# A two-layer decoder on one core: the second layer's attention of the latents is rewritten as one unrolled stream over its eight heads

## The edit

The loop over the heads becomes one Python loop over all 472 tiles, unrolled on TensorE, ScalarE and VectorE. The context is loaded, and its mean and variance are taken, during the first mixture; the constants are loaded and the scales computed during the LSTM step. Rows of the context are normalised, transposed and split between the tiles of head one. The weights of all heads are folded ahead of the first head, the query projection into the key weights as well, so that the queries come from `latents` in one matmul per group. The outputs carry their denominator in column 129. The bound on the scores takes only the sum of squares, and the branch is taken if that exceeds 40²/256. The latents' two layer norms become one. In both mixtures the copy of `picks` moves from ahead of the tiles to behind the fourth. The exact search waits for one more step in the first cross attention.

```diff
 def mixture(nc, kept, ps, a, layer):
+            @block.gpsimd
+            def _(pool):
+                if not layer:
+                    pool.wait_ge(s_w_down, 3 * 16)
+                    ctx = a["ctx_1024"][0]
+                    for n, (lo, hi) in enumerate(z_parts):
+                        rows = ctx[lo * P:hi * P, :] if n < 2 else ctx[LAST:LC, :]
+                        pool.dma_start(z[:, lo:hi, :], rows.rearrange("(t p) c -> p t c", p=P)).then_inc(s_rows[n], 16)
...
-                act.wait_ge(s_picks, 16)
-                nc.scalar.activation(picks[:, :, :], picks_in[:, :, :], ACT.Copy).then_inc(s_picks_kept, 1)
...
+                    if i == 3:
+                        act.wait_ge(s_picks, 16)
+                        nc.scalar.activation(picks[:, :, :], picks_in[:, :, :], ACT.Copy).then_inc(s_picks_kept, 1)
...
+                def context(lo, hi):
...
+                    for t in range(lo, hi):
+                        nc.vector.bn_stats(z_stats[:, t, :], z[:, t, :]).then_inc(s_z_stats, 1)
+                    for t in range(lo, hi):
+                        dve.wait_ge(s_z_stats, lo + hi)
+                        nc.vector.bn_aggr(z_moments[:, t, :], z_stats[:, t, :]).then_inc(s_z_stats, 1)
...
                     product(i)
+                    context(5 * (i - LAG), 5 * (i - LAG + 1))
                 for i in range(NH - LAG, NH):
                     weigh(i)
+                    context(5 * (NH - LAG) + 3 * (i - NH + LAG), 5 * (NH - LAG) + 3 * (i - NH + LAG + 1))
...
 def latent_attention(nc, kept, ps, a):
...
+                def fold(h, s):
+                    k, before = h % 2, h // 2 * 4 + s
+                    pe.wait_ge(s_folded[k], before)
+                    folded = late["folded"][k]
+                    if s in (0, 2):
+                        w = w_k if s == 0 else w_v
+                        last = nc.tensor.matmul(ps[:, k, 0:2 * P], w[:, h * P:(h + 1) * P], late["mix"], start=True, stop=True)
...
+                def query(h, g):
...
+                    for c in range(2):
+                        last = nc.tensor.matmul(ps[:, region(h, g) + c, :], r_of[:, h, g * P:(g + 1) * P], latents[:, c * HALF:(c + 1) * HALF],
+                                                start=True, stop=True)
...
-                with pe.Fori(1, H1 - 1) as h:
-                    head(h)
-                head(H1 - 1, after=False)
...
+                for h in range(2, H1, 2):
+                    for s in range(4):
+                        fold(h, s)
+                        fold(h + 1, s)
+                check(0)
+                for n in range(ALL + 2):
+                    h, t = divmod(n, NZ)
+                    if n < ALL:
                         scores(h, t)
+                    if n >= 2:
+                        weigh(*divmod(n - 2, NZ))
...
+                    if h == 0 and t >= 2 and t % 2 == 0 and t // 2 + 1 < NI:
+                        turn_context(t // 2 + 1)
+                    if h and t in OUTPUTS:
+                        outputs(h - 1, OUTPUTS.index(t))
+                    if h + 1 < H1:
+                        late_by = min(h, 1)
+                        for g in range(2):
+                            if t == QUERY_AT[late_by][g]:
+                                query(h + 1, g)
+                            if t == SQUARE_AT[late_by][g]:
+                                square_sums(h + 1, g)
+                        if t == EXACT_AT[late_by]:
+                            check(h + 1)
...
                 def check(h):
+                    bits = nc.vector.value_load(bound[0:1, 0:1].bitcast(I32))
+                    with dve.If(bits > LIMIT_BITS):
+                        exact(h)
```

More of the change, by code:

```diff
@@ L1120, in weigh @@
                     nc.vector.tensor_tensor(hidden[i % NB][:, :], hidden[i % NB][:, :], turned, ALU.mult).then_inc(s_hidden, 1)
+                def context(lo, hi):
+                    if layer:
+                        return
+                    lo, hi = min(lo, NK), min(hi, NK)
+                    for n, (first, end) in enumerate(z_parts):
+                        if lo <= first < hi:
+                            dve.wait_ge(s_rows[n], 16)
+                    for t in range(lo, hi):
[3 more added lines that the diff above has]
+                        nc.vector.bn_aggr(z_moments[:, t, :], z_stats[:, t, :]).then_inc(s_z_stats, 1)
                 step(nc.vector.memset(zero[:, :], 0.0), s_zero, wait=False)
@@ new lines, in latent_attention @@
+    OUTPUTS = (3, 6)
+    QUERY_AT = [(34, 40), (12, 20)]
+    SQUARE_AT = [(38, 44), (16, 24)]
+    BOUND_AT, EXACT_AT = (47, 27), (50, 31)
+    x, ident = kept["x"], kept["ident"]
+    late = latent_constants(kept)
+    z, z_low, u, squares = kept["z"], kept["z_low"], [kept["u_media"], kept["u_latents"]], kept["squares"]
+    rounded, whole_ring = [pair[0] for pair in kept["ring"]], [pair[1] for pair in kept["ring"]]
+    exps, high, low = whole_ring[0:2], rounded[2:4], rounded[4:6]
+    w_q, w_k, w_v, w_o = whole_ring[0:4]
@@ new lines, in latent_attention, with region, pair, exact_counts @@
+    with ExitStack() as stack:
+        m = Memory(nc, stack, "hed")
+        z_high = m.sb("z_rows_high", [P, NZ, P], F32R)
+        z_rows = [z_high, z_low]
+        z_cols = [m.sb(f"z_cols_{n}", [P, NZ * P], F32R) for n in ("high", "low")]
+        latents = m.sb("latents", [P, T])
+        r_of = m.sb("r_of", [P, H1, 2 * P + 2])
+        w2 = m.sb("w2", [P, H1, 2, P + 1])
+        r = [[[m.sb(f"r{k}_{g}_{part}", [P, T], F32R) for part in ("high", "low")] for g in ("media", "latents")] for k in range(2)]
+        ones = m.sb("ones", [P, P], F32R)
+        peak, bound, minus, inverse = m.sb("peak", [P, 2]), m.sb("bound", [P, 1]), m.sb("minus", [P, 2]), m.sb("inverse", [P, 2, 2])
+        fresh = m.sb("fresh", [P, 1])
+        row_max, chunk_max = m.sb("row_max", [P, NT]), m.sb("chunk_max", [P, NT])
+        s_fresh, s_vec, s_var, s_root, s_rows, s_set, s_bias = (m.sem(n) for n in (
+            "fresh_loaded", "vector_step", "variance", "root", "latent_rows", "set", "output_bias"))
+        s_z, s_z_turned, s_rows_high, s_rows_low, s_cols_high, s_cols_low, s_masked = (m.sem(n) for n in (
+            "z", "z_turned", "rows_high", "rows_low", "columns_high", "columns_low", "rows_masked"))
+        s_turned, s_lat_a, s_lat_v, s_lcols_high, s_lcols_low, s_lrows_high, s_lrows_low = (m.sem(n) for n in (
+            "latents_turned", "latents_scalar", "latents_vector", "latent_columns_high", "latent_columns_low", "latent_rows_high", "latent_rows_low"))
+        s_fold, s_folded = ([m.sem(f"{n}{k}") for k in range(2)] for n in ("fold", "folded"))
+        s_r, s_r_high, s_r_low, s_sq, s_sq_sum, s_peak, s_bound = (m.sem(n) for n in (
+            "r", "r_high", "r_low", "squares", "square_sums", "peaks", "bound"))
+        s_score, s_exp, s_high, s_low, s_weighted = (m.sem(n) for n in ("scores", "exps", "exps_high", "exps_low", "weighted"))
+        s_u_media, s_u_latents, s_u_end, s_y, s_inv, s_added = (m.sem(n) for n in (
+            "u_media", "u_latents", "u_latents_end", "outputs", "inverse", "added"))
+        x_pe, x_dve = ([m.sem(f"exact_{n}{h}") for h in range(H1)] for n in ("tensor", "vector"))
+        def region(h, g):
+            return 4 if h == 0 and g == 0 else 6
+        def pair(first):
+            return bank[:, first * HALF:(first + 2) * HALF]
+        def exact_counts(h, i):
+            staged = max(i - 2, 0) if h == 0 else 0
+            return i * NT + staged, 1 + i * (NT + 1) + 5 * staged
@@ L1506, in _ @@
             def _(sp):
[L1507 to L1514 removed]
+                sp.dma_start(fresh[:, :], a["fresh"]).then_inc(s_fresh, 16)
+                sp.wait_ge(s_fresh, 16)
@@ new lines, in square_sums, with check @@
+                def square_sums(h, g):
+                    pe.wait_ge(s_sq, 2 * h + g + 1)
+                    pe.wait_ge(s_r_low, 2 * h + g + 1)
+                    for c in range(2):
+                        last = nc.tensor.matmul(ps[:, region(h, g) + c, :], ones[:, :], squares[:, c * HALF:(c + 1) * HALF], start=True, stop=True)
+                    last.then_inc(s_sq_sum, 1)
+                def check(h):
+                    pe.wait_ge(s_bound, h + 1)
+                    bits = nc.tensor.value_load(bound[0:1, 0:1].bitcast(I32))
+                    with pe.If(bits > LIMIT_BITS):
+                        exact(h)
@@ L1540, in weigh @@
+                    if h == 0:
+                        if t < NM:
+                            pe.wait_ge(s_rows_low, t // U0 + 1)
+                            if t == NM - 1:
+                                pe.wait_ge(s_masked, 2)
+                        else:
+                            pe.wait_ge(s_lrows_low, 1)
+                    pe.wait_ge(s_low, n + 1)
                     first, last_tile = (0, NM - 1) if t < NM else (NM, NZ - 1)
                     for c in range(2):
-                        for n, (zp, e) in enumerate(((0, high), (0, low), (1, high))):
```

(199 more changed lines are left out.)

769 lines of the change are left out of this document (338 added, 431 removed).

## What the kernel has to compute

```python
# x: (1, 1024, 128); ctx_1024: (1, 6404, 128); latents = _layernorm(x)
xn = _layernorm(ctx, gamma_media, beta_media)
ln = _layernorm(latents, gamma_lat, beta_lat)
q = ln @ Wq + bq
kv = jnp.concatenate([xn, ln], axis=1) @ Wkv + bkv
k, v = jnp.split(kv, 2, axis=-1)
q, k, v = (to_heads(t) for t in (q, k, v))      # 8 heads of 128
sim = jnp.einsum('bhid,bhjd->bhij', q * 128 ** -0.5, k)
out = jnp.einsum('bhij,bhjd->bhid', softmax(sim), v)
x = x + merge_heads(out) @ Wo + bo
```

## Where the time went without the edit

| what | value |
| --- | --- |
| time, median of 3 runs | 2797.97 us (2794.25 to 2807.65) |
| profiled execution, own time | 2795.86 us |
| profiled execution, span | 2794.0 us |
| TensorE busy | 2457.2 us (88%) |
| ScalarE busy | 1991.7 us (71%) |
| VectorE busy | 1048.7 us (38%) |
| mean granted clock of TensorE | 0.943 |
| stretch 1060 to 1160 us: TensorE busy, granted clock | 36.3 us of 100, 0.57 |
| stretch 1160 to 2600 us: TensorE busy, granted clock | 1384.8 us of 1440, 0.98 |

### One profiled run, no edit

How to read it: one execution, slowest core, us unless ns; L and a number is a source line. 1 busy time by engine, 2 the same in 40 slices (tenths; PEclk the granted TensorE clock), 3 DMA queues, 4 the chain that set the end, 5 groups by cost and what they waited for, 6 DMA issues and landing times. The chain is left out here.

```text
span 2794.0 us, 33118 instructions
## 1 busy us (share of the span) xinstructions
PE 2457.2 (88%) x12882; PEld 1587.2 (57%) x12882; DVE 1048.7 (38%) x1569; ACT 1991.7 (71%) x1821; POOL 75.1 (3%) x85
## 2 busy tenths in 40 slices
PE   4848888888888793599999999998999999999979
PEld 3632222222222381278777777887777777778858
DVE  4850000000000256544454454444544545444454
ACT  1529999999999723478678576776786776777831
POOL 0510000000000001000000000000000000000000
PEclk8759999999999895699999999999999999999989
DMA  2100000000000102000000000000000000000010
GB/s 31 39 3 1 1 1 1 1 1 1 1 1 1 52 1 57 2 1 1 4 1 1 5 1 1 4 1 5 0 1 5 1 1 4 1 2 1 1 64 8
DMA packets 36631, 21.55 MB, mean 8 GB/s; under 512 B 14304, under 2 KB 33472, under 8 KB 36352
## 3 DMA queue, kind: packets, MB, share of 16 engines
q1 hardware_dynamic: 36480, 19.31, 2.7%
HBM read 18.78 MB, written 0.52 MB: 7 GB/s over the span
## 5 line engine op out<-in xcount | busy, mean ns | idle before, releaser
L1849 DVE TENSOR_TENSOR hed_exps_low<-hed_exps,hed_exps_high 128x1024 fp32r<-128x1024 f32 x472 | 587.0, 1244 | 775.5 <-ACT hed_exps_high L1667 775.3
L767 ACT ACTIVATE loop_exps<-ps 128x1536 f32<-128x1536 f32 x544 | 733.4, 1710 | 26.8 <-PE ps L693 26.8
L1662 ACT ACTIVATE hed_exps<-ps,hed_minus 128x1024 f32<-128x1024 f32 x472 | 527.5, 1117 | 214.0 <-PE ps L1530 213.8
L1667 ACT ACTIVATE hed_exps_high<-ps,hed_minus 128x1024 fp32r<-128x1024 f32 x472 | 527.8, 1118 | 117.9 <-PE ps L1543 117.1
L702 PE MATMUL ps<-loop_exps,ctx_values 128*9 128x512 f32 x3264 | 428.5, 597 | 0.3 <-ACT loop_exps L767 0.3
L1543 PE MATMUL ps<-hed_exps_high,lat_z_rows_high 128*128 128x512 f32 x944 | 372.4, 394 | 6.1 <-DVE hed_exps_low L1849 6.1
L1543 PE MATMUL ps<-hed_exps_low,lat_z_rows_high 128*128 128x512 f32 x944 | 376.3, 399 | 0.0
L1543 PE MATMUL ps<-hed_exps_high,lat_z_rows_low 128*128 128x512 f32 x944 | 374.4, 397 | 0.0
L693 PEld LDWEIGHTS ps<-loop_query_rows,ctx_key_rows 32*128 32x128 f32 x1632 | 102.8, 182 | 476.3 <-ACT loop_exps L767 460.0
L1530 PE MATMUL ps<-hed_r_media_high,lat_z_cols_high 128*128 128x512 f32 x816 | 339.4, 416 | 30.6 <-ACT hed_exps_high L1667 16.9
L693 PE MATMUL ps<-loop_query_rows,ctx_key_rows 32*128 32x512 f32 x1632 | 275.0, 498 | 81.7 <-ACT loop_exps L767 79.8
(11 more groups left out here) (332 smaller groups left out, 1939.6 us busy)
## 6 DMA issues: line engine op xcount, KB each, us to landing
ctxb_rows<-in_ctx SPq DMA_DIRECT2D x16, 192.0 KB, 2.4
mix_picks_in<-in_picks SPq DMA_DIRECT2D x1, 1024.0 KB, 9.9
mix_w_in<-in_mix_expert_gate SPq DMA_DIRECT2D x1, 768.0 KB, 5.9
mix_w_in<-in_mix_expert_up SPq DMA_DIRECT2D x1, 768.0 KB, 7.6
mix_w_in<-in_L_ffn_exp_gate SPq DMA_DIRECT2D x1, 704.0 KB, 4.8
mix_w_in<-in_L_ffn_exp_up SPq DMA_DIRECT2D x1, 704.0 KB, 6.4
mix_picks_in<-in_picks SPq DMA_DIRECT2D x1, 704.0 KB, 7.7
mix_w_down<-in_L_ffn_exp_down SPq DMA_DIRECT2D x1, 704.0 KB, 9.2
```

The lines of the kernel that those rows point to most:

```text
L767: nc.scalar.activation(exps[:, u % RING, :, :], ps[:, WIDE * (u % 2):WIDE * (u % 2) + WIDE, :], ACT.Exp).then_inc(s_exp, 1)
L1662: nc.scalar.activation(exps[t % 2][:, :], pair, ACT.Exp, bias=minus[:, 0:1]).then_inc(s_exp, 1)
L1667: nc.scalar.activation(high[t % 2][:, :], pair, ACT.Exp, bias=minus[:, 0:1]).then_inc(s_high, 1)
L1849: nc.vector.tensor_tensor(low[t % 2][:, :], exps[t % 2][:, :], high[t % 2][:, :].bitcast(F32), ALU.subtract).then_inc(s_low, 1)
```

## Expected

The prediction took TensorE to set the pace in the heads. Its terms, 70 (heads) + 45 (ahead of them) + 8 (close) - 15 (head one) - 5 (first mixture) = 103 us saved, gave 2692 us, range 2650 to 2755.

## On the chip

Faster: a run takes 6.9% less time than it did.

The changed kernel takes 2607.44 us, median of 4 runs (2605.32 to 2609.95), beside 2800.59 us before (4 runs); the ratio is 0.9308, 95% interval 0.9292 to 0.9324. It is 193 us faster, where 2692 us was predicted, with 2650 us as the lower end. The profiled execution has a span of 2606.5 us, 187.5 us less than before.

A forecast was written before the change was run, and what follows sets the result against it.

The forecast's parts named there:

- the forecast gave 10 us: Each head: removed small matmuls and less idle time on TensorE save about 10 us, 70 us for seven heads.
- 3 us of idle time: TensorE in each head: 3 us of idle time saved, with 3.7 us standing before the scores' first matmul.
- 2.1, 1.7 and 3.5 us per head: TensorE's removed matmuls per head: query projection 2.1 us, denominators 1.7 us, sums of ones and folds 3.5 us.
- 15 us back: Head one takes in the context's normalising: 45 transposes and VectorE's extra work lose about 15 us.
- 45 us forecast: Stretch ahead of the heads: of 97.6 us, an estimated 52 us remain, so 45 us are saved.
- 5 us were charged: First mixture: 51 statistics in VectorE's queue can wait for the context's load; 5 us lost, moved picks copy already offset.
- The close of the last head: End of the last head: its shorter close gives perhaps 8 us.
- The feared exact search: Any head: new bound may pass 40, so exact search runs; about 200 us per head, ending near 2895 us.

## Afterwards

### Why the prediction named the right places and half the gain

The direction held, and so did the mechanism in the heads: TensorE sets the pace there, a tile stays at 2.78 us (2.76 us after), and the gain comes from what stands between the tiles and ahead of them. The size was off: 103 us forecast, 187.5 us in the traces and 193 us by the medians, outside the range. (A gain of 103 us from the 2797.97 us before gives 2695 us and not the 2692 us that were stated, which changes nothing here.)

- **The main cause is the heads, 111.7 us of the 187.5.** A head went from 186.6 to 170.6 us on the mean of seven, 16.0 us, where the forecast gave 10 us. With the heads unrolled and their border opened in the old kernel a head took 179.0 us, so 53 us of the 111.7 are the borders; the other 59 us came with the small matmuls that went.
- **The step that failed: "3 us of idle time" at the border of two heads.** It counted 3.7 us per head, the idle time ahead of the first score matmul of a tile alone, and kept part of it. In one head inside the loop TensorE stood idle for 6.8 us in all, and the clock fell behind the stalls, which the step left out. At the loop's turn TensorE stood 2.13 and 1.38 us, the granted clock was 0.74 in the 13 us around it, and matmuls started 0.43 us apart instead of 0.23. With the loop alone unrolled in the old kernel a head became 3.8 us shorter (2775.41 us in all, 24 us faster): a 3.3 us wait for ScalarE took the turn's place, and the clock fell behind six of seven such waits. Behind that wait stood a copy on VectorE that took 2.90 us beside an addition on GpSimd, where it takes 0.69 us without one. With the border opened as well a head became 7.6 us shorter (2747.69 us, 52 us faster than before): idle time went from 6.8 to 0.7 us, the matmuls of the tiles from 169.5 to 167.2 us, and the clock stayed up. So the border was worth 7.6 us per head, not 3: over seven heads 32 us of the miss. Unrolling alone gives half of it; opening the border without unrolling was not run.
- **The removed matmuls, estimated at 2.1, 1.7 and 3.5 us per head, were sized nearly right.** Against these 7.3 us, a head loses 8.4 us on the mean from the opened old kernel to the changed one. In one head the small matmuls went by starts from 12.4 to 7.0 us, idle time from 0.7 us to none, and the tiles' own matmuls from 167.2 to 164.3 us. That last part is in some measure time of the small matmuls that a sum by starts puts down to the tile behind them: with the query matmuls issued three times in the changed kernel, added matmuls that its starts had put at 5.3 us made a head 6.9 us longer. What makes up the rest of the 2.9 us is open.
- **"15 us back" in head one was wrong.** That term added VectorE's extra work to TensorE's. With the context normalised ahead of head one again the kernel was 19 us slower, and head one only 3.7 us shorter, which is the own time of the 45 transposes (3.7 us by starts). VectorE's work fitted into its idle time: a tile leaves it half free. The stretch as a whole became 4.6 us shorter, so head one gained some 8 us besides, which the sum counted for the seven later heads alone.
- **Ahead of the heads, 45 us forecast, 56.3 us measured.** 52 us were to remain and 41.6 us do: the folds of heads three to eight took from 1102.2 to 1119.2 us, 17 us for twelve rounds, or 1.4 us each. Moving the context's chunks into head one makes up 24.0 us of the gain: with them put back ahead of it, the first scores came 24.0 us later.
- **The first mixture lost nothing.** 5 us were charged for the context's statistics and load, net of the moved copy of `picks`; it ran from 961.7 to 1052.2 us before and from 962.1 to 1052.7 us after, 90.5 and 90.6 us. What either did by itself was not measured.
- **The second mixture, which the sum left out, gained 5.7 us.** Before, `picks` was on its chain with 9.87 us of transfer, for which ScalarE waited 4.4 us, and a 1.91 us copy; the copy moved behind the fourth tile. That this is the cause is read from the chain, as no run moved the copy alone. The close of the last head gave 10.7 us for 8.
- **The feared exact search did not run.** None of its matmuls or reductions stands in the trace of the changed kernel, and no head has room for its 200 us.

The misses add, with rounding: 32 (border) + 10 (the rest of the heads) + 20 (head one) + 11 (preparation) + 5 (first mixture) + 6 (second) + 3 (close) - 1 (LSTM step) = 86 us, against 187.5 - 103 = 84.5 us.

### What to carry to other kernels

Where one engine sets the pace, size a border between two iterations by all that follows it: the stall, the wait that will take its place once it is gone, and the slower matmuls behind it. Look for the wait behind the wait: here the copies at the border, one of which took four times as long beside an addition on GpSimd (2.90 us for 0.69), closed it without a loop as well. That an odd number of tiles shares two buffers was mended in the same run, so what it cost by itself is not shown. Work handed to an engine that is half idle between the tiles cost here only what it added to the engine that is full: 3.7 us of transposes in head one.

### What the runs showed of the hardware

TensorE's granted clock over 13 us around a border: the kernel before, then with its loop unrolled, there also the first border of all (busy time of each engine in the stretch; then clock, DMA):
```profile
1727.00:1740.00 13.00, 10.38 (x33) 7.92 (x34) 3.57 (x4) 4.36 (x4) 1.62 (x1) 0.74 0.01 3
```
```profile
1733.00:1746.00 13.00, 9.70 (x38) 7.58 (x37) 6.22 (x5) 8.70 (x9) 1.60 (x1) 0.87 0.00 0
1365.00:1378.00 13.00, 9.71 (x49) 7.79 (x48) 6.96 (x6) 9.39 (x10) 2.33 (x1) 1.00 0.00 0
```
The clock fell from 2.4 to 1.2 GHz behind six of the seven idle stretches of 3.29 to 3.31 us with the loop unrolled, and behind those of 2.13 and 1.38 us with a few matmuls between; it stayed at 2.4 GHz behind the first of the seven and behind waits of 1.2 us. The Trainium skill, page "TensorE: Matmul & The Clock Gate", section "HAM oscillation — how this bites in real kernels", tells of idle gaps between matmuls that throttle the clock again; six of these seven gaps agree.

VectorE's copy of the queries' low parts, 128x1024 numbers, ran 48 times in the kernel before, with its loop unrolled and with its border opened. Nine copies ran beside GpSimd's addition of two such tiles and took 2.89 to 2.90 us; the other 39 did not and took 0.68 to 0.69 us. The addition took 3.4 to 3.5 us beside the copy and 2.3 to 2.4 us otherwise.

A matmul of 512 columns in full precision shows as two records, which started 0.43 us apart at 2.4 GHz where they stood in a row, against 0.23 us for one in the rounded type.
